# Small products on TensorE in place of VectorE's square transposes, VectorE's work in a new order, and the last weighing of each group ordered by head

### Which function is being tuned?

```python
def conv1x1(Wm):
    y = jnp.einsum('oc,bchw->bohw', Wm, x)
    return y.reshape(B, h, dh, N)              # B=8, C=768, h=12, dh=64, N=1024
q = conv1x1(Wq); k = conv1x1(Wk); v = conv1x1(Wv)
scores = jnp.einsum('bhdn,bhdm->bhnm', q, k) * scale
attn = jax.nn.softmax(scores, axis=-1)
out = jnp.einsum('bhnm,bhdm->bhdn', attn, v).reshape(B, C, H, W)
return jnp.einsum('oc,bchw->bohw', Wp, out)
# the layer:  x = x + attention(group_norm(x)), 32 groups of channels, all float32
```

### What was edited?

- `turn_maxima` and `add_quads` leave VectorE. Each is now one product on TensorE with an identity matrix (`eye`, a new input) in float32: the maxima are turned into rows [8, 128], and the partial sums [128, 32] are turned and added over the four quarters into [32, 32], in a PSUM bank of the row maxima. VectorE copies the first out (`maxima_rows`) and takes the reciprocal of the second straight from PSUM.
- In step 5 of a group (turned maxima) and in step 0 (sums) TensorE makes the small product after the chunk, then weighs, and only then makes the maximum unit. The sums and reciprocals are taken in step 0 rather than in steps 0 to 2, ahead of that step's maximum on VectorE.
- `whole_heads` stands in step 1, between the maximum unit and the column sum, and no longer first in step 2.
- The weighing of a group's first and last step goes head by head, hi and lo; `take_low` waits for its first head alone before the first copy.
- The early output products are spread over steps 86 to 95 in another order, their number unchanged.

```diff
-    WHOLE_AT, SUM_AT, QUADS_AT, RECIP_AT, SCALE_AT = 2, 0, 1, 2, 6
+    WHOLE_AT, SUM_AT, QUADS_AT, RECIP_AT, SCALE_AT = 2, 0, 0, 0, 6
...
+            def turn_maxima(g, bank):
+                pe.wait_ge(joined, g + 1)
+                pe.matmul(psum[0:2 * QT, bank, 0:P], neg_max[:], eye[:, 0:P], start=True, stop=True).then_inc(rows_turned, 1)
+            def add_quads(g, bank):
+                pe.wait_ge(part_done, g + 1)
+                pe.matmul(psum[0:SQUARE, bank, 0:SQUARE], part[:], eye[:, P:P + SQUARE], start=True, stop=True).then_inc(total_ready, 1)
...
             def maximum_unit(g, u, banks):
+                if u == 0 and g > 1:
+                    pe.wait_ge(neg_done, g)
+                if u == UNITS_BEFORE and g > 1:
+                    pe.wait_ge(recip_done, g - 1)
...
             def weigh(s):
+                order = [(i, c) for i in range(2) for c in range(2)] if t in (0, MT - 1) else [(i, c) for c in range(2) for i in range(2)]
+                for i, c in order:
...
+                    if t == MT - 1 and (i, c) == (0, 1):
+                        mm.then_inc(first_head, 1)
...
+                turns = s % MT == JOIN_AT and s // MT + 1 < G
+                adds = s % MT == QUADS_AT and s > 0
+                if turns:
+                    turn_maxima(s // MT + 1, ROWS)
+                if adds:
+                    pe.wait_ge(max_done, min(s + UNITS_BEFORE + UNITS, G * UNITS))
+                    add_quads(s // MT - 1, ROWS)
+                if turns or adds:
+                    weigh(s - LAG)
                 if group < G:
                     maximum_unit(group, unit, rows)
...
             def take_low(g):
-                act.wait_ge(pv_done, MT * (g + 1))
                 wait(act, whole_done, 2 * g)
                 for i in range(2):
+                    if i == 0:
+                        act.wait_ge(first_head, g + 1)
+                    else:
+                        act.wait_ge(pv_done, MT * (g + 1))
                     act.copy(low_half[OWN[i], :], psum[OTHER[i], VALUES + i, :]).then_inc(low_taken, 1)
...
-                if g > 0 and t == WHOLE_AT:
-                    whole_heads(g - 1)
                 if joins:
-                    join_halves(g + 1)
+                    maxima_rows(g + 1, ROWS)
+                if g > 0 and t == SUM_AT:
+                    sum_parts(g - 1)
                 if g > 0 and t == QUADS_AT:
-                    turn_quads(g - 1)
-                if g > 0 and t == RECIP_AT:
-                    reciprocals(g - 1)
+                    reciprocals(g - 1, ROWS)
                 if group < G:
                     unit_max(group, unit, rows)
-                if joins:
-                    turn_maxima(g + 1)
-                if g > 0 and t == SUM_AT:
-                    sum_parts(g - 1)
+                if t == JOIN_AT - 1 and g + 1 < G:
+                    join_halves(g + 1)
+                if g > 0 and t == WHOLE_AT - 1:
+                    whole_heads(g - 1)
                 column_sums(s)
-                if joins:
-                    maxima_rows(g + 1)
...
-                if g > 0 and t == QUADS_AT:
-                    add_quads(g - 1)
```

More of the change, by code:

```diff
@@ L41, in f32, with build @@
     return ap.bitcast(F32)
-def build(nc, x, wqk, wv, wp, avg_in, recip_dram, out):
+def build(nc, x, wqk, wv, wp, avg_in, eye_in, recip_dram, out):
     C, N = x.shape
@@ L101, in build @@
     EARLY_OUTS = 2
-    EARLY_AT = {STEPS - EARLY_OUTS * (KT - 1) + m: (m % EARLY_OUTS, m // EARLY_OUTS) for m in range(EARLY_OUTS * (KT - 1))}
+    EARLY_AT = {86: ((1, 0),), 87: ((1, 1),), 88: ((1, 2),), 90: ((1, 3),), 91: ((0, 0),), 92: ((0, 1),), 93: ((1, 4),), 94: ((0, 2),), 95: ((0, 3), (0, 4))}
     Q_SLOTS = 3
@@ L133, in build @@
         half_max = sb("half_max", [P, 2, QT, 2])
-        neg_max = sb("neg_max", [P, SQUARE])
-        flipped = sb("flipped", [SQUARE, P])
+        neg_max = sb("neg_max", [P, 2 * QT])
+        eye = sb("eye", [P, P + SQUARE])
         turned = [sb(f"turned{s}", [2 * QT, P], F32R) for s in range(2)]
         part = sb("part", [P, SQUARE])
-        quads = sb("quads", [SQUARE, TURNS, SQUARE])
         compact = sb("compact", [SQUARE, SQUARE])
@@ L228, in build @@
         avg_here = sem("avg_here")
+        eye_here = sem("eye_here")
         raw_in = [sem(f"raw_in{s}") for s in range(2)]
@@ L231, in build @@
         set_done = sem("set_done")
-        neg_clear = sem("neg_clear")
         w_hi_done = sem("w_hi_done")
@@ L257, in build @@
         joined = sem("joined")
-        flips = sem("flips")
+        rows_turned = sem("rows_turned")
         neg_done = sem("neg_done")
@@ L266, in build @@
         pv_done = sem("pv_done")
+        first_head = sem("first_head")
         low_taken = sem("low_taken")
@@ L269, in build @@
         part_done = sem("part_done")
-        quads_done = sem("quads_done")
-        total_done = sem("total_done")
+        total_ready = sem("total_ready")
         recip_done = sem("recip_done")
@@ L351, in _ @@
             sp.dma_start(avg[:], avg_in).then_inc(avg_here, 16)
+            sp.dma_start(eye[:], eye_in).then_inc(eye_here, 16)
             load_piece(0)
@@ L446, in scores @@
                 keys = slice(t * P, (t + 1) * P)
+                if s == 0:
+                    pe.wait_ge(neg_done, 1)
                 if t == 0:
@@ L472, in weigh @@
                     pe.wait_ge(v_lo_done, g // 2 + 1)
[L473 to L476, removed]
+                pe.wait_ge(p_hi_done, 2 * (s + 1))
+                order = [(i, c) for i in range(2) for c in range(2)] if t in (0, MT - 1) else [(i, c) for c in range(2) for i in range(2)]
+                for i, c in order:
+                    if c == 1:
                         pe.wait_ge(p_lo_done, s + 1)
[L478 to L483, removed]
+                    if t == 0 and c == 0:
+                        wait(pe, whole_done, 2 * g - 1 + i if g else 0)
+                    mm = pe.matmul(psum[:, VALUES + i, :], v_parts[g // 2 % 2][:, t, 2 * i:2 * i + 2, :].rearrange("p f d -> p (f d)"),
+                                   (p_hi, p_lo)[c][:, s % SPLITS, i * BANK:(i + 1) * BANK], start=(t == 0 and c == 0), stop=(t == MT - 1 and c == 1))
+                    if t == MT - 1 and (i, c) == (0, 1):
+                        mm.then_inc(first_head, 1)
                 mm.then_inc(pv_done, 1)
@@ L530, in _ @@
                     maximum_unit(0, u, rows_first)
+                if u == UNITS + 1:
+                    pe.wait_ge(eye_here, 16)
+                    turn_maxima(0, SCORES)
             for s in range(16 - CHUNKS_BEFORE, 0):
@@ L553, in _ @@
                     pe.wait_ge(max_done, G * UNITS)
-                if s in EARLY_AT:
-                    out_products(*EARLY_AT[s])
-                if s >= LAG:
+                for n, kt in EARLY_AT.get(s, ()):
+                    if (n, kt) == (0, 0):
+                        pe.wait_ge(recip_done, G - 1)
+                    out_products(n, kt)
+                if s >= LAG and not (turns or adds):
                     weigh(s - LAG)
@@ L562, in _ @@
             pe.wait_ge(p_hi_done, 2 * STEPS)
+            add_quads(G - 1, SCORES + 1)
             for kt in range(KT - 1):
@@ L567, in _ @@
                 wait(pe, y_done, n - len(OUT_BANKS) + 1)
+                if OUT_BANKS[n % len(OUT_BANKS)] == SCORES + 1 and n < len(OUT_BANKS):
+                    pe.wait_ge(recip_done, G)
                 for kt in range(KT - 1 if n <= EARLY_OUTS else 0, KT):
@@ L788, in join_halves, with maxima_rows @@
                 dve.wait_ge(max_done, (g + 1) * UNITS)
[L789 to L801, removed]
+                wait(dve, rows_turned, g)
+                dve.tensor_reduce(neg_max.rearrange("p (i t) -> p i t", i=2), half_max[:], AX.X, ALU.min).then_inc(joined, 1)
+            def maxima_rows(g, bank):
+                dve.wait_ge(rows_turned, g + 1)
                 wait(dve, top_in, 32 * (g - 1))
-                dve.tensor_reduce(turned[g % 2][:], flipped[0:2 * QT, :].rearrange("r (n a) -> r n a", a=1), AX.X, ALU.min).then_inc(neg_done, 1)
+                dve.tensor_copy(turned[g % 2][:], psum[0:2 * QT, bank, 0:P]).then_inc(neg_done, 1)
             def column_sums(s):
@@ L829, in sum_parts, with reciprocals @@
                 dve.wait_ge(parts_done, MT * (g + 1))
-                wait(dve, quads_done, TURNS * g)
+                wait(dve, total_ready, g)
                 dve.tensor_reduce(part[:], parts.rearrange("p t c -> p c t"), AX.X, ALU.add).then_inc(part_done, 1)
[L833 to L840, removed]
+            def reciprocals(g, bank):
+                dve.wait_ge(total_ready, g + 1)
                 wait(dve, recip_out, 16 * g)
[L842 to L846, removed]
+                dve.reciprocal(compact[:], psum[0:SQUARE, bank, 0:SQUARE]).then_inc(recip_done, 1)
             def set_constants(i, k_slot, q_slots):
@@ L859, in _ @@
                 projected_lo(n)
```

(10 more changed lines are left out.)

### What does the profiler show before the change?

The page is one execution under the profiler, slowest core; times in us unless marked ns, Lnnn a source line. Parts: engine busy times, 40 slices in busy tenths (PEclk is TensorE's granted clock), DMA queues, the critical chain, the costliest instruction groups (busy, mean ns, idle before and its releaser), DMA issues.

```text
span 493.1 us, 7475 instructions; the slowest of 8 cores (489.2 to 493.1 us)
## 1 busy us (share of the span) xinstructions
PE 445.5 (90%) x1918; PEld 361.7 (73%) x1918; DVE 364.3 (74%) x499; ACT 286.6 (58%) x524; POOL 316.0 (64%) x149
## 2 busy tenths in 40 slices
PE   0699999999989899898999989899997878788997
PEld 0579999977768678686777867687775656567885
DVE  3756433069998978988999978999988999983111
ACT  0657311257767677676776758777785779773000
POOL 0439300037968759795796958978696979992500
PEclk9899999999999989998999989999997989998999
DMA  7463100012021020111102010022111111104344
GB/s 220 127 195 101 26 0 1 0 40 53 6 50 50 22 76 23 54 24 46 52 22 77 22 55 22 23 75 55 44 44 34 34 34 54 45 11 129 128 137 141
DMA packets 14488, 28.96 MB, mean 59 GB/s; under 512 B 2704, under 2 KB 2928, under 8 KB 14448
## 3 DMA queue, kind: packets, MB, share of 16 engines
q1 hardware_dynamic: 14448, 28.48, 20.4%
HBM read 18.94 MB, written 3.19 MB: 45 GB/s over the span
## 4 chain that ended last, share of the span: by engine, by line
PE 71%; DVE 9%; issue 8%; ACT 4%; POOL 4%; DMA 2%; DVEq 0%; SPq 0%; ACTq 0%; POOLq 0%
PE psum L405 17%; PE psum L482 15%; PE psum L465 13%; PE psum L422 10%; PE psum L492 9%; PE psum L439 7%; POOL p_lo L689 3%; DVE parts L812 3%; ACT p L631 2%; DMA v<-in_x 2%; DVE v L826 2%; DVE half_max L784 2%; ACT low_half L640 1%; DVE scalars L764 1%; ACT p_hi L633 1%
## 5 line engine op out<-in xcount | busy, mean ns | idle before, releaser
L689 POOL TENSOR_TENSOR p_lo<-p,p_hi 128x1024 fp32r<-128x1024 f32 x96 | 230.9, 2415 | 66.7 <-ACT p_hi L633 66.6
L631 ACT ACTIVATE p<-psum 128x512 f32<-128x512 f32 x192 | 116.2, 605 | 80.6 <-PE psum L465 79.5
L784 DVE TENSOR_REDUCE half_max<-psum 128x2 f32<-128x1024 f32 x96 | 116.9, 1218 | 59.2 <-PE psum L439 57.2
L812 DVE TRANSPOSE_TENSOR_REDUCE parts<-p 128x32 f32<-128x1024 f32 x96 | 118.6, 1237 | 3.9 <-ACT p L631 1.7
L405 PE MATMUL psum<-xn,w_parts 128*128 128x512 f32 x432 | 114.6, 399 | 3.1 <-ACT xn L596 2.4
L633 ACT ACTIVATE p_hi<-psum 128x512 fp32r<-128x512 f32 x192 | 116.8, 608 | 0.0
L465 PE MATMUL psum<-q,k 128*128 128x512 f32 x384 | 107.5, 401 | 0.3 <-ACT p_hi L633 0.3
L405 PEld LDWEIGHTS psum<-xn,w_parts 128*128 128x128 f32 x432 | 83.3, 194 | 21.4 <-issue 3.9
L465 PEld LDWEIGHTS psum<-q,k 128*128 128x128 f32 x384 | 74.0, 194 | 18.1 <-issue 2.1
L482 PE MATMUL psum<-p_hi,v_parts 128*128 128x512 f32 x192 | 65.1, 412 | 16.7 <-DVE v L826 16.7
L482 PE MATMUL psum<-p_lo,v_parts 128*128 128x512 f32 x192 | 61.9, 404 | 5.8 <-POOL p_lo L689 5.8
(11 more groups left out here) (79 smaller groups left out, 434.5 us busy)
## 6 DMA issues: line engine op xcount, KB each, us to landing
raw_weights<-in_wqk SPq DMA_DIRECT2D x10, 384.0 KB, 4.4
v<-in_x SPq DMA_DIRECT2D x6, 512.0 KB, 9.5
k<-k SPq DMA_DIRECT2D x24, 128.0 KB, 2.3
q<-q SPq DMA_DIRECT2D x24, 128.0 KB, 2.3
recip_all<-recip_rows SPq DMA_DIRECT2D x24, 128.0 KB, 2.9
p<-in_x SPq DMA_DIRECT2D x12, 256.0 KB, 3.4
out<-p SPq DMA_DIRECT2D x12, 256.0 KB, 3.4
v<-in_wv SPq DMA_DIRECT2D x6, 384.0 KB, 3.5
```

Of the source, the lines that this page charges most:

```text
L631: act.activation(p32[:, s % P_SLOTS, place], psum[:, bank + i, :], ACT.Exp, scale=SCALE).then_inc(exp_done, 1)
L689: pool.tensor_tensor(p_lo[:, s % SPLITS, :], p32[:, s % P_SLOTS, :], f32(p_hi[:, s % SPLITS, :]), ALU.subtract).then_inc(p_lo_done, 1)
L784: dve.tensor_reduce(half_max[:, :, u // 2, u % 2], banks, AX.X, ALU.max, negate=True).then_inc(max_done, 1)
L812: dve.tensor_reduce(parts[:, t, :], p32[:, s % P_SLOTS, :].rearrange("p (c j) -> p c j", j=SQUARE), AX.X, ALU.add, apply_transpose=True).t ...
```

### How fast was the old version?

| | before |
|---|---|
| median of 3 runs | 494.33 us (493.36 to 506.85) |
| the profiled execution's own time | 494.6 us |
| its span in the profile, slowest core | 493.1 us (cores 489.2 to 493.1) |
| TensorE (PE) busy | 445.5 us, 90% |
| VectorE (DVE) busy | 364.3 us, 74% |
| GpSimd (POOL) busy | 316.0 us, 64% |
| ScalarE (ACT) busy | 286.6 us, 58% |
| share of the chain that ended last | PE 71%, DVE 9%, issue 8%, ACT 4%, POOL 4% |

### What was predicted before the run?

TensorE, nearly without a gap in the 96 steps, was taken to set the time through its waits and products. Savings of 18 us less 7 and 8 us gave 3 to 4 us less, 494.3 to about 490.5 us, range 484 to 496.

### Faster or slower?

Slower: a run takes 3.7% more time than it did.

The kernel after takes 511.52 us (median of 4 runs, 510.79 to 512.30), against 493.85 us for the kernel before in the same rounds. The ratio is 1.0367, with a 95% interval of 1.0351 to 1.0382: it is slower by 17 to 19 us. One execution of the kernel before took 506.85 us, far above its others, and is left out of that ratio.

What follows compares the result with a forecast made beforehand.

Steps and rivals of the forecast that it cites:

- the new wait: TensorE waiting in step 0 for the sum: 0.6 us in 9 groups, 1.6 us in the two last, 8 us added.
- the small products: 24 small products newly given to TensorE, estimated at 0.3 us each, hence 7 us added.
- The wait for the added heads: TensorE's wait at each new group's first weighing: moving the addition earlier should remove some 13 of 16.7 us.
- the wait for the maxima: TensorE's 4.7 us wait for row maxima: VectorE shedding transposes should take some 3 us from it.
- The wait for p_lo: TensorE's 5.8 us wait for p_lo: the new spacing at the end may save 2 us.
- The turned maxima: TensorE's waits for the turned maxima were claimed to hide behind a weighing, with no time added.
- The way to the other side: Step 0 hand-over delays VectorE's following maximum, 2 us per group: 510 us worst, 499 if half; over 2% slower given 0.07.

### Why was the prediction wrong?

The prediction was 490.5 us, within 484 to 496 us, a little less than the 494 us before; the measured time is 511.52 us. The direction was wrong.

**The main cause.** TensorE is made to wait for the sum of the column sums in step 0 of every group but the first, 20.9 us in 11 waits, in the middle of its stream. With the product of the sums, the weighing behind it and the reciprocal one step later, the kernel took 485.4 us instead of 511.52. With everything else of the kernel after in its place and that product reading constant data, so that it need not wait for the sum, the kernel took 494.2 us; 9.3 us of waits for the reciprocal of the same step were left there.

**The step that failed: the new wait, put at 8 us.** It measured 20.9 us. The prediction took the sum's chain to be a column sum and the sum of parts, ready 0.6 us after TensorE asks in nine groups and 1.6 us in two (8.6 us, rounded down to 8). The trace shows 1.83 to 1.99 us in the nine and 1.56 and 2.24 us in the two. The chain had left out VectorE's low parts of a projection. They are made every fourth step, and so, as long as there are projections, in the last step of a group, between the last column sum and the sum of parts: 1.41 us. With them moved behind the sum, the wait in those groups was 0.61 to 0.68 us, so the 0.6 us was right for the chain as it was imagined. The trace of the kernel before shows them at this place (start us, length us):

```profile
277.38 1.24 DVE L812 TRANSPOSE_TENSOR_REDUCE parts<-p 128x32 f32<-128x1024 f32 x1
278.64 1.41 DVE L777 TENSOR_TENSOR k<-psum,k 64x512 fp32r<-64x512 f32 x2
...
281.34 0.63 DVE L831 TENSOR_REDUCE part<-parts 128x32 f32<-128x256 f32 x1
...
295.50 1.41 DVE L777 TENSOR_TENSOR k<-psum,k 64x512 fp32r<-64x512 f32 x2
```

The column sum that the prediction read, ending at 295.47 us, was that of a step in the middle of a group, used in place of a last one; even behind it the low parts follow at 295.50 us.

**What a wait costs was sized by its idle time alone.** The prediction added up waits and products and had no term for the clock. After the wait at 288 us in the kernel after, the granted clock read 0.70 and 0.50 in the next two windows of 2 us, and products came every 0.425 instead of 0.225 us. In the kernel after such a fall made a group 1.6 us longer. In the first nine groups the kernel after has six falls and the kernel before three, on the slowest core of each. These groups took 16.3 us more, and the rest of the span took the same. Of the 16.3 us, 5.4 are idle time and 10.9 busy time; as an estimate the small products are 5.5 us of the busy time (9 of their 12 pairs, of 7.3 us) and three more falls 4.8 us. Why the clock fell behind some waits and not behind others stays open. So the wait that was put too low is 12.9 us of the 21 us by which the forecast missed. The rest is not assigned to single steps; the three more falls are the largest part of it that the traces show.

**The wait for the added heads, put at 13 of 16.7 us less: right.** It fell to 1.0 us. But the sum that took it as a plain gain was too simple. With this part of the change alone, the kernel took 484.16 us, 9 us less than before and not 13 or more, because the wait for the maxima rose from 4.7 to 15.0 us.

**The small products, put at 7 us: right in size.** They are busy 4.6 and 2.7 us, 7.3 us together, though each is two short instructions and not the one of 0.3 us that the estimate took. What the prediction had as 3 us saved on the wait for the maxima was 1.5 us in the kernel after (4.7 to 3.2 us). Their return shows only where TensorE waits neither for the heads nor for the sum: there the wait for the maxima is 4.0 us with them (the sum asked for a step later, 485.4 us) and 15.0 us without them (all transposes on VectorE, 484.16 us). The exchange is even.

**The wait for p_lo, put at 2 us less:** 2.5 us less (5.8 to 3.3 us). The turned maxima, said to hide behind a weighing, did so in all but one group each way (1.2 and 1.1 us).

**The way to the other side** was named as the hand-over in step 0, at 499 to 510 us, with half of the wait for the heads lost. The place was right, the mechanism was not: nearly all of the wait for the heads came back, and the loss of 2 us per group is TensorE's own wait for the sum, not the delay of VectorE's next maximum (TensorE waited 3.2 us for maxima in all). That its 510 us lies near the measured 511.52 us is luck. It was given too small a chance, since the chain before the sum had not been read to its end.

The Trainium skill, page "Trainium Kernel Development and Optimization", section "Performance Expectations", calls matmul busy time a bad metric for how close a kernel is to its roofline, because matmuls are pipelined. The trace agrees that they overlap: products start every 0.225 us and show 0.39 us each, so a stop hides part of itself. The weight loads stood idle 25.7 us before the product of the sums, where the products show 20.9 us.

### What carries over to other kernels?

When work moves from a slack engine to the one that sets the pace, the question is not only what the work costs but when its input is ready: list everything in the producer's program order between the last input and the result, including work of a period that falls there by chance. A product that merely consumes a sum can be placed a step after the sum, provided its buffer and the consumers behind it allow: here 26 us hung on that one step, and 1.6 us of waiting were left at the product. And a removed wait is worth its length only until the next engine's lateness shows, so measure each part of a change alone.

### What was not expected of the hardware?

- In the kernel after, a wait of 1.8 to 2.0 us of TensorE was followed by some 3.5 us at a granted clock near 0.5 in some groups and by none in others of the same execution: windows of 14 us around the waits at 198, 259, 290, 351 and 383 us read 0.88, and those around the waits at 230 and 322 us read 1.00. A longer wait did not mean a surer fall: with VectorE's low parts moved behind the sum, eight waits of 2.0 to 2.3 us in the same groups were followed by one. What decides was not tested.
- That kernel had two waits in most groups, 0.68 and about 2.1 us, and its profiled execution had a clock of 0.987 and took 513.38 us; its other executions took 516.07 to 517.89 us. The clock's toll is thus not fixed by the kernel alone.
- Two float32 products with an identity cost little in TensorE's stream: the one of 32 columns held it for 0.15 us (290.41 to 290.56 us), and the 24 instructions of 128 columns were busy 273 ns each.
